# Out sums turned back ahead of the table products, and all eight table loads issued by SyncE

### What does this kernel compute?

```python
xs, xd = (x[edge_src], x[edge_dst])
s1 = jnp.concatenate([xs[:, :8], xd[:, :8]], axis=1)
v1 = jnp.concatenate([xs[:, 8:].reshape(E, 8, 3), xd[:, 8:].reshape(E, 8, 3)], axis=1)
w = _mlp(emb, fc1_w1, fc1_w2)            # 512 weights per edge
vdot1 = jnp.einsum('euk,ek->eu', v1, sh1) / SQRT3
s_t = a1 * (jnp.einsum('eu,euw->ew', s1, Wss) + jnp.einsum('eu,euw->ew', vdot1, Wvv))
v_t = a1 * (jnp.einsum('eu,euw->ew', s1, Wsv)[:, :, None] * sh1[:, None, :] + jnp.einsum('euk,euw->ewk', v1, Wvs))
w2 = _mlp(emb, fc2_w1, fc2_w2)           # 384 weights per edge
...
edge_out = jnp.concatenate([jnp.tanh(scal), (vecs * jnp.tanh(gates)[:, :, None]).reshape(E, 24)], axis=1)
edge_out = edge_out * norm[:, None]
return jax.ops.segment_sum(edge_out, edge_dst, num_segments=num_nodes)
```

### What was edited?

SyncE calls `load_windows` twice, for tiles 0 to 3 and 4 to 7; ScalarE's `load_near` is gone, and with it the semaphore by which SyncE waited for ScalarE's loads before it reloaded the addresses. On ScalarE `node_scalars` moves behind `row_scalars`. On TensorE `receivers` moves from ahead of `hidden` to behind `four_sums_turned`; `hidden`, which writes the same bank as the products of `hidden_near`, waits for these to be read. On VectorE `receiver_dots` and `dot_products` change places.

```diff
-        windows_begun = sem("windows_begun")
...
                 wait(sp, window_begun, at.n(1, -2))
                 sp.sem_inc(begun, 1)
-                wait(sp, windows_begun, at.n(1, 1) if i is None else min(i + 1, NS))
-                sp.sem_inc(begun, 1)
                 sp.dma_start(near_base[:, p, G * lo:G * hi],
...
                 load_windows(nc.sync, p, 0)
+                load_windows(nc.sync, p, G // 2)
...
-            def load_near(a):
-
-                p = a.par
-                act.wait_ge(near_base_in[p], a.k(16))
-                act.sem_inc(begun, 1)
-                wait(act, d_mm, a.before(2).n(1, 1))
-                act.sem_inc(begun, 1)
-                wait(act, t_stored, a.before(1).k(16, 16 * (LEAD - 1)))
-                act.sem_inc(begun, 1)
-                load_windows(nc.scalar, p, G // 2)
-                act.sem_inc(windows_begun, 1)
...
                     if four is not None:
                         out_sums_out(four)
-                    if one is not None and fast:
-                        load_near(one)
-                    if two is not None:
-                        node_scalars(two)
                     if four is not None:
                         tanh_out(four)
                     if zero is not None:
                         hidden_out(zero, is_general)
                     if one is not None:
                         row_scalars(one)
+                    if two is not None:
+                        node_scalars(two)
+                    if one is not None:
                         row_vectors(one)
...
                 wait(pe, hid_done, a.n())
                 if not is_general:
+                    wait(pe, near_out, a.before(2).n(2, 2))
                     wait(pe, t_out, a.before(2).n(1, 2 * LEAD))
...
                     if four is not None:
                         out_sums(four)
-                    if two is not None:
-                        receivers(two, three, is_general)
                     if zero is not None:
                         hidden(zero, is_general)
                     if four is not None:
                         four_sums_turned(four, windows, more)
+                    if two is not None:
+                        receivers(two, three, is_general)
...
                     if four is not None:
                         q_first(four)
                     if two is not None:
-                        receiver_dots(two)
+                        dot_products(two, ring)
                     if four is not None:
                         q_second(four)
                     if two is not None:
-                        dot_products(two, ring)
+                        receiver_dots(two)
                         cross_sum(two)
```

### What does the profiler show before the change?

How to read it: one execution, slowest core, us unless ns; L and a number is a source line. 1 busy time by engine, 2 the same in 40 slices (tenths; PEclk the granted TensorE clock), 3 DMA queues, 4 the chain that set the end, 5 groups by cost and what they waited for, 6 DMA issues and landing times.

```text
span 6454.9 us, 221061 instructions
## 1 busy us (share of the span) xinstructions
PE 5421.0 (84%) x59272; PEld 4890.0 (76%) x59272; DVE 4640.7 (72%) x7823; ACT 3287.8 (51%) x10591; POOL 4663.4 (72%) x6483
## 2 busy tenths in 40 slices
PE   2488888888888888888888888888888888888887
PEld 1377777777777777777777777777777777777776
DVE  6477777777777777777777777777777777777776
ACT  2455555555555555555555555555555555555553
POOL 1477777777777777777777777777777777777773
PEclk6699999999999999999999999999999999999998
DMA  3444444444444444444444444444444444444442
GB/s 103 116 86 87 89 89 86 90 89 86 90 88 87 90 87 87 90 86 88 89 88 88 89 88 89 87 89 89 87 89 89 86 90 89 86 90 87 88 89 58
DMA packets 1763877, 570.61 MB, mean 88 GB/s; under 512 B 1624794, under 2 KB 1721804, under 8 KB 1763478
## 3 DMA queue, kind: packets, MB, share of 16 engines
q1 hardware_dynamic: 1428533, 464.10, 32.1%
q0 software_dynamic: 103168, 53.03, 6.2%
q10 hardware_dynamic: 232128, 52.93, 3.7%
HBM read 262.60 MB, written 96.89 MB: 56 GB/s over the span
## 4 chain that ended last, share of the span: by engine, by line
SPq 28%; issue 18%; PE 17%; DMA 10%; ACTq 9%; ACT 8%; POOL 8%; DVE 2%; POOLq 0%; DVEq 0%
PE p L1404 11%; DMA work<-hid_parts 9%; ACTq L524 5%; SPq L524 5%; ACT spare L1112 4%; SPq L521 4%; POOL nodes L890 4%; PE pw L1399 3%; SPq L559 3%; ACTq L521 3%; SPq L538 3%; SPq L641 2%; SPq L637 2%; POOL hid_rest L879 2%; SPq L596 1%
## 5 line engine op out<-in xcount | busy, mean ns | idle before, releaser
L890 POOL DMA_INDIRECT nodes<-x_rows,near x3224 | 3094.6, 960 | 699.6 <-issue 666.5
L1404 PE MATMUL p<-identity,prods 128*128 128x128 f32 x20956 | 2571.0, 274 | 1.7 <-DVE prods L1762 1.1
L1404 PEld LDWEIGHTS p<-identity,prods 128*128 128x128 f32 x20956 | 2284.9, 142 | 2.9 <-issue 2.1
L1399 PE MATMUL pw<-w_stack,work 128*128 128x128 bf16 x16120 | 1241.7, 220 | 486.8 <-DVE prods L1762 405.7
L1399 PEld LDWEIGHTS pw<-w_stack,work 128*128 128x128 bf16 x16120 | 976.8, 98 | 796.8 <-DVE prods L1762 523.7
L1824 DVE TENSOR_TENSOR along<-p,r_all 128x192 f32<-128x192 f32 x403 | 144.1, 358 | 1653.8 <-ACT th L1105 1653.8
L1782 DVE TENSOR_TENSOR prods<-pw,M 128x1024 f32<-128x1024 f32 x806 | 973.9, 1208 | 1.0 <-PE pw L1399 1.0
L1073 ACT ACTIVATE prods<-pz 128x64 f32<-128x64 f32 x403 | 114.9, 285 | 1390.6 <-issue 1383.4
L1386 PE MATMUL pz<-work 128*128 128x64 f32 x6448 | 767.9, 272 | 1.6 <-DMA work<-t_rows 1.3
L1386 PEld LDWEIGHTS pz<-work 128*128 128x128 f32 x6448 | 755.0, 193 | 2.0 <-issue 1.5
L1112 ACT ACTIVATE spare<-node_iota,near 128x42 f32<-128x42 f32 x3224 | 748.1, 315 | 0.0
(11 more groups left out here) (174 smaller groups left out, 8233.1 us busy)
## 6 DMA issues: line engine op xcount, KB each, us to landing
t_rows<-t_stage SPq DMA_DIRECT2D x205, 256.0 KB
nodes<-x_rows,near POOLq DMA_INDIRECT x3224
work<-t_rows ACTq DMA_DIRECT2D x1612, 32.0 KB
work<-t_rows SPq DMA_DIRECT2D x1612, 32.0 KB
emb<-emb_parts SPq DMA_DIRECT2D x403, 60.0 KB, 1.6
emb_stack<-emb SPq DMA_DIRECT2D x403, 60.0 KB
emb<-in_emb_t SPq DMA_DIRECT2D x403, 40.0 KB
emb_stack<-emb SPq DMA_DIRECT2D x403, 40.0 KB
```

The source lines that it names most:

```text
L890: nc.gpsimd.indirect_dma_start(nodes[:, p, t, :], None, x_rows, bass.IndirectOffsetOnAxis(ap=near[:, 1 - p, 3, t:t + 1], axis=0)).then_inc ...
L1399: mm = nc.tensor.matmul(pw[:, slot, t, :], hid_t[:, layer, a.par, t, :], w2_stack[:, lo:lo + W], start=True, stop=True)
L1404: return nc.tensor.matmul(out, column, identity[:, :], start=first, stop=last, is_transpose=True)
```

### How fast was the old version?

| | before |
|---|---|
| time, median of 3 runs | 6451.55 us (6449.1 to 6456.16) |
| the profiled execution's own time | 6456.76 us |
| its span | 6454.9 us |
| PE busy | 5421.0 us (84%) |
| DVE busy | 4640.7 us (72%) |
| ACT busy | 3287.8 us (51%) |
| POOL busy | 4663.4 us (72%) |
| mean granted TensorE clock | 0.977 |
| chain that ended last | SPq 28%, issue 18%, PE 17%, DMA 10%, ACTq 9%, ACT 8%, POOL 8%, DVE 2% |

### What did the forecast say?

A loop through ScalarE and SyncE bound the old kernel; after the change SyncE alone would: 1330 us more work less 641 us of waits leaves 689, so 6451.55 + 689 = about 7140 us, range 6920 to 7320.

### What happened to the run time?

Slower: a run takes 12.1% more time than it did.

The changed kernel takes 7233.35 us (median of 8 runs, 7224.02 to 7247.6) against 6454.11 us for the kernel before beside it: a ratio of 1.121, 95% interval 1.1198 to 1.1222. That is 779 us more, 1.93 us in each of the 403 periods.

What follows compares the result with a forecast made beforehand.

Steps and rivals of the forecast that it cites:

- The frame: On SyncE: 1330 us of added work less 641 us of vanishing waits leaves 689 us; SyncE alone sets the period.
- One term: On SyncE: the second group of four address reads and loads costs 3.3 us a period, net of one wait.
- The gain: Loads off ScalarE and table products from ahead of the turned sums would by itself free up to 4 us a period.
- The other side: SyncE's issuing stretches with its waits; the loop loses at least 1.90 us a period, about 5690 us; faster 0.07.

Runs made afterwards that it cites:

- the kernel with five issues: The changed kernel with SyncE's last four table loads joined into one transfer from a constant address, without their four address reads: 6428.75 us, ratio 0.998.

### Why was the prediction right?

**The main cause.** SyncE's in-order stream of instructions sets the period. A second group of four address reads and four issues makes it 17.12 us a period long, where a period took 15.14 us before, and the kernel takes 7233 us where it took 6454. With only the eight loads moved to SyncE and the old order kept, the kernel took 7221 us. With the same bytes on the same queue, but the last four loads as one issue from a fixed address, it took 6429 us. Four more register loads a period on SyncE, with no transfer, took it to 7812 us.

**The frame was right.** The prediction was 7140 us, 6920 to 7320. Its sum was SyncE's added work, 403 times 3.3 us, less the 641 us that SyncE had spent waiting. Those waits did vanish, all but 24 us, and what the other engines gained went into waiting for SyncE's transfers, as the prediction said: TensorE's wait for the transposes rose from 79.6 to 613.6 us.

**One term was a little small.** The loads went from about 1.95 us for four to 5.41 and 5.61 us for eight, so the second group is 3.46 to 3.65 us, less about 0.1 us for the wait that goes. 3.45 x 403 = 1390, less the 617 us of waits that vanished, is 773 us; measured were 779. The forecast of 689 missed by the size of the added group, 3.3 where some 3.45 us were right. It had been estimated from a stretch that mixed waits with reads. A cleaner figure was at hand: the same four reads and issues took ScalarE 3.45 us a period in the kernel before (1383.4 us in 401 periods).

**The gain was put too high.** The prediction said that taking the loads off ScalarE and the table products from ahead of the turned sums would free up to 4 us a period by itself. It did not: with SyncE relieved by the joined issue the changed order took 6429 us, 0.2% under before, or 0.04 us a period. The new order alone, ScalarE still issuing four loads, was 1.35% slower. In that kernel with the joined issue the chain goes from the transpose through TensorE, in order, and the moved table products now stand in it ahead of the work that follows:

```profile
3030.58 3.14 DMA work<-hid_parts
...
3033.86 0.61 PE pw L1386 x8
3034.46 1.75 PE p L1391 x16
...
3039.46 0.22 PE p L1465 x2
3039.68 1.73 PE pz L1373 x16
3041.41 0.45 PE pw L1386 x8
```

Here `p L1465` are the turned out sums and `pz L1373` the table products, 1.73 us of the chain. VectorE still waited 1035.7 us for the tanh in that run. SyncE's issuing was still 25% of the whole chain, beside TensorE's 36%, so the run does not price the changed order without SyncE. That the place of the products costs what ScalarE's relief gave is read from this chain; no run put the products alone back. The error did not touch the forecast time, since SyncE's stream covered it.

**The other side.** The rival was that SyncE's issuing stretches with what it waits for, for 5690 us. The loads show that it is work: four issues took 1.93 to 1.96 us before, where SyncE had waits to spare, and the first four of eight took 1.93 us in the changed kernel (3022.84 to 3024.77 in its chain), where it had none. They do not shrink when there is no room.

**What only looked like a cause.** TensorE's busy time grew by 509 us, as much as two thirds of the loss, and its granted clock between 1000 and 6000 us fell from 1.00 to 0.90. These are that stretch before, after the change, with the loads moved alone in the old order, and with the four added reads; the clock is the third number from the end, and the first figure behind the 5000.00 is TensorE's busy time.

```profile
1000.00:6000.00 5000.00, 4355.58 (x48134) 3937.52 (x48132) 3649.20 (x6263) 2622.93 (x8575) 3776.15 (x5276) 1.00 0.43 88
```

```profile
1000.00:6000.00 5000.00, 4246.45 (x42708) 3949.80 (x42707) 3340.28 (x5560) 2372.32 (x7605) 3363.30 (x4684) 0.90 0.38 78
```

```profile
1000.00:6000.00 5000.00, 4066.66 (x42739) 3737.50 (x42737) 3271.11 (x5565) 2383.08 (x7612) 3352.76 (x4686) 0.90 0.37 78
```

```profile
1000.00:6000.00 5000.00, 3939.66 (x39291) 3665.38 (x39292) 3075.24 (x5112) 2184.22 (x6994) 3076.10 (x4305) 0.87 0.34 72
```

With the loads moved alone the clock was 0.90 too, so the new order is not needed for it; by itself, with ScalarE's loads back, it brought the clock to 0.96. With four more reads a period it was 0.87, while the time grew by no more than the reads' own price. The lower clock does not set the time here. That it comes from TensorE's longer waits for SyncE fits these runs; no run took it apart. The Trainium skill, "TensorE: Matmul & The Clock Gate", in Part 1 on the clock gate, ties the lower clock to an idle TensorE. The runs agree: over the whole span TensorE waited 79.6 us for the transposes before, at 1.00, 613.6 us after the change and 1051.0 with the loads moved alone, both at 0.90, and 1253.3 with four more reads, at 0.87.

The Trainium skill, "DMA: Bandwidth & Descriptors", section "Issuing engines are not separate DMA queues", says that issuing from several engines saves only the time on the sequencer, which is usually small relative to the DMA. The first half agrees with these runs: the loads cost SyncE time, and the same bytes in one issue cost next to none. The second half is no guide here: SyncE had no room for that time, and each period became 1.93 us longer.

### What carries over to other kernels?

An engine that only issues transfers has no busy time on the page; read its load from its timeline and from the sum of its waits, which is all the room that it has. When a transfer moves to it, count every address read and every issue in its order, and set them against that room. Where several transfers can be joined, look at that before choosing the engine: here the joined issue on SyncE took 6429 us, and the four loads on ScalarE, in the old order, 6446. The joined issue fetched fixed rows and not those that the tiles need, so it prices the joining and is no finished kernel.

### What did the runs show that was not expected?

One issue for 128 KB in 256-byte rows took SyncE 0.43 us, from a fixed address, where a 32 KB issue with an address from a register took 0.33 to 0.35 us in the chain of that kernel: four times the bytes for about 1.3 times the time. Four address reads into registers took 1.44 us of SyncE a period, about three quarters of what the four issues that use them take (about 1.95 us). A queue that carried 517 MB instead of 464 held nothing up: the kernel with five issues was as fast as the one before. And the new order alone lowered TensorE's granted clock with SyncE's loads as they were: 0.96 between 1000 and 6000 us, against 1.00 before. In that run TensorE's wait for the load of the embeddings rose from 33.5 to 303.3 us, in every second period; whether that brought the clock down, and which of the two cost the 90 us, no run took apart.
